# One piece of the experts' weights per pair of heads on GpSimd, and the table scatters at a round's end

## The chip, the cores and the metric

One core of a Trainium2 chip runs the whole program. The metric is device time in microseconds (us). The kernel before takes 1369.67 us, the median of 3 runs (1366.39 to 1370.58). What is read below comes from one profiled execution of it.

## What is computed

For 8 sequences of 512 tokens with 256 features each:

```
x = x + attention(cond(x))          # cond: one linear layer per sequence, its weights chosen by itok
x = x + ffn(cond2(x))               # cond2: wide layer + LoRA, relu, back to 256
attention: 16 heads of 16 features, causal mask, softmax, output product
ffn:       8 experts; a gate, the best 2 of 8 per token; each expert is
           256 -> 512 -> gelu -> 512 -> gelu -> 256, with biases
```

The work of the change is the preparation of the experts' weights: 8 experts, each 128 partitions of 4096 numbers (w1, w2 and w3 side by side). The matmuls of the last stage want each weight as two float32r numbers, a high part and the rest. GpSimd makes these two parts while attention runs and writes them to device memory, from where they are loaded before each expert's turn.

## The kernel before

The program has two stages. The first is a loop of nine rounds, counted here from 0. Round b computes the attention of sequence b (rounds 0 to 7) and the cond2 layer and the gate of sequence b-1 (rounds 1 to 8), and it gives the tokens of an earlier sequence their slots in a table sorted by expert. The second stage walks over 71 tiles of 128 gathered rows, expert by expert.

Each engine has its own program, written out in order; semaphores join them, and no engine reorders. A round of attention has an opening (the projections) and 34 steps. A pair of heads takes three steps: scores of a third of the tiles each, and five steps later the transposed scores `st`, of which ScalarE takes the exponential into `probs_t`. On the diagonal tiles GpSimd must then zero what the mask forbids: this is a "triangle", done with two `affine_select` instructions after the second third (u = 1) and two after the last third (u = 2) of every pair (`allowed`). Eight pairs of heads make four quads, and for each quad TensorE multiplies `probs_t` with the values `v_sb`. This product, called pv here, waits until GpSimd has done both triangles of the quad's second pair:

```
pe.wait_ge(s_pmask, 2 * (b * PAIRS + 2 * (quad + 1)))
```

Between triangles GpSimd works on the weights, in 64 pieces of 128 x 512 numbers (256 KB), eight per round after four at the start. `load_piece` waits until both stores of the piece before have landed (there is one buffer `w_rest`) and issues the load. `split_piece` waits for the load, copies to `w_high` (float32r), subtracts it from `w_rest`, and issues the two stores to `wsplit`. Four pieces of a round stand inside the pairs: the load behind the triangles of an even pair, the split behind those of the next. The other four stand one behind the other after the last pair. `put` scatters 128 token numbers per instruction into the table `id_table` in device memory, eight instructions a sequence; inside the pairs of round b, two behind each split, those of sequence b-3.

After the eight rounds GpSimd scatters what is left, and the sorted table is read back before the second stage begins.

Of the kernel before, what the change touches and what calls it, by code (L numbers as in the profile page):

```python
# [28 lines left out]
B, S, D = 8, 512, 256  # L29
# [14 lines left out]
NE = 8  # L44
# [10 lines left out]
PUTS = 2 * TB  # L55
# [8 lines left out]
W_PIECES = W_ALL // W_PIECE  # L64
# [4 lines left out]
PAIRS = HEADS // 2  # L69
# [50 lines left out]
LORA_STEPS = {14: (0, 1), 17: (1, 2), 20: (2, 3), 23: (3, 4)}  # L120
LOW_STEPS = {15: (0, 1), 18: (1, 2), 24: (2, 3)}
BASE_AT = {0: 0, 1: 1, 2: 2, 3: 3, 15: 4, 16: 5, 18: 6, 19: 7}
IN_STEPS = PAIRS // 2
FIRST_PIECES = 4


# [106 lines left out]
def build_kernel(nc, xT, x_cond_w, x_cond_b, itok, wq, wk, wv, wo, wi_t, wo_t, lora_at, lora_wb, lora_ao, lora_bo, lora_bt, wf_t,  # L233
# [9 lines left out]
    with outer:  # L243
# [3 lines left out]
        def sem(name):  # L247
            return outer.enter_context(nc.semaphore(name))
# [207 lines left out]
        s_pads = sem("s_pads")  # L456
        s_tile_c = sem("s_tile_c")
        s_hots = sem("s_hots")
        s_put = sem("s_put")
# [33 lines left out]
        def drained(eng, name, rd):  # L493
            i, k = rd.plan[name]
            eng.wait_ge(free[i], rd.start(i, k + 2))
# [216 lines left out]
        def _(pe):  # L712
# [151 lines left out]
            def turn(rd):  # L864
# [9 lines left out]
                for step in range(STEPS):  # L874
# [7 lines left out]
                    if score is not None:  # L882
                        g, u = score
                        if u == 0:
                            drained(pe, ("qs", g), rd)
                            drained(pe, ("ks", g), rd)
                        for half in range(2):
                            n = ("s", g, u, half)
                            vacant(pe, n, rd)
                            for c, (_, cols) in enumerate(query_tiles(u)):  # L890
                                mm(at(n, rd)[:, cols.stop - P:cols.stop], id_b[:, :], mask_b[:, :], start=(c == 0),
                                   stop=False, skip_group_check=True)
                        for c, (i, cols) in enumerate(query_tiles(u)):
                            for half in range(2):
                                n, r = ("s", g, u, half), STRIP * half
                                ins = mm(at(n, rd)[:, cols], q_sb[r:r + STRIP, g, i * P:(i + 1) * P],
                                         k_sb[r:r + STRIP, g, 0:(i + 1) * P], start=False, stop=True,
                                         skip_group_check=True)
                                if c == len(SCORE_CHUNKS[u]) - 1:
                                    done(ins, n, rd)  # L900
# [161 lines left out]
        def _(act):  # L1062
# [80 lines left out]
            def turn(rd):  # L1143
# [19 lines left out]
                for step in range(STEPS):  # L1163
                    if b is None:
                        for n_fill, piece in rd.fillers(step):
                            take(rd, n_fill, piece)
                        continue
                    _, late, m, quad, _, _ = work_at(step)
                    if late is not None:
                        g, u = late  # L1170
# [27 lines left out]
                    if p is None and step in BASE_AT:  # L1198
                        if step == 0:
                            act.wait_ge(s_mid, 16 * N_MID)  # L1200
                        if BASE_AT[step] == BASE_PIECES // 2:
                            drained(act, ("wg", 0), rd)
                        high, _, raw = base_piece(BASE_AT[step])
                        nc.scalar.copy(high, raw).then_inc(s_base_high, 1)
# [392 lines left out]
        def _(pool):  # L1597
# [3 lines left out]
            def allowed(rd, g, u, tiles):  # L1601

                drained(pool, ("st", g, u, 1), rd)
                at_0, at_1 = (PT_AT[kb] // P for kb in tiles)
                for half in range(2):
                    blocks = probs_t[:, (2 * g + half) % PT_SLOTS, :].rearrange("p (n c) -> p n c", c=P)
                    diag = blocks[:, at_0:at_1 + 1:at_1 - at_0, :]
                    ins = nc.gpsimd.affine_select(diag, diag, [[0, 2], [1, P]], ALU.is_ge, 0.0, base=0,  # L1608
                                                  channel_multiplier=-1)
                ins.then_inc(s_pmask, 1)  # L1610

            def load_piece(n):

                b, piece = divmod(n, W_PIECES)
                cols = slice(piece * W_PIECE, (piece + 1) * W_PIECE)
                if n:
                    pool.wait_ge(s_wsplit, n * 32)
                pool.dma_start(w_rest[:, :], w_all[b:b + 1, :, cols].rearrange("o p n -> (o p) n")).then_inc(s_wpiece, 16)

            def split_piece(n):  # L1620

                b, piece = divmod(n, W_PIECES)
                cols = slice(piece * W_PIECE, (piece + 1) * W_PIECE)
                pool.wait_ge(s_wpiece, 16 * (n + 1))
                nc.gpsimd.tensor_copy(w_high[:, :], w_rest[:, :]).then_inc(s_whigh, 1)  # L1625
                pool.wait_ge(s_whigh, n + 1)
                nc.gpsimd.tensor_tensor(w_rest[:, :], w_rest[:, :], w_high[:, :].bitcast(F32), ALU.subtract  # L1627
                                        ).then_inc(s_wlow, 1)
                pool.wait_ge(s_wlow, n + 1)
                for part, src in enumerate((w_high[:, :].bitcast(F32), w_rest[:, :])):  # L1630
                    pool.dma_start(wsplit[b:b + 1, :, part, cols].rearrange("o p n -> (o p) n"), src  # L1631
                                   ).then_inc(s_wsplit, 16)

            def put(q, first, last):

                if q < 0:
                    return
                if first == 0:
                    pool.wait_ge(s_put, q + 1)
                    if q == 0:  # L1640
                        pool.wait_ge(s_pads, 16)
                for i in range(first, last):
                    t, c = divmod(i, 2)
                    nc.gpsimd.indirect_dma_start(  # L1644
                        id_table, bass.IndirectOffsetOnAxis(ap=slot_id[:, q % 2, c, t:t + 1], axis=0),
                        route_sb[:, 2 * NE + q * TB + t:2 * NE + q * TB + t + 1], None,
                        bounds_check=NE * CAP - 1, oob_is_err=False).then_inc(s_id_put[q % 2], 16)
# [4 lines left out]
            for b in range(B):  # L1652
                rd = Round(b)
                for g in range(PAIRS):
                    allowed(rd, g, 1, (0, 3))
                    allowed(rd, g, 2, (1, 2))
                    n = FIRST_PIECES + b * W_PIECES + g // 2
                    if g % 2 == 0:
                        load_piece(n)
                    else:  # L1660
                        split_piece(n)
                        put(b - 3, g // 2 * PUTS // 4, (g // 2 + 1) * PUTS // 4)
                for k in range(W_PIECES - IN_STEPS):
                    n = FIRST_PIECES + b * W_PIECES + IN_STEPS + k
                    if n < NE * W_PIECES:
                        load_piece(n)
                        split_piece(n)

            for q in range(B - 3, B):
                put(q, 0, PUTS)  # L1670
            pool.wait_ge(s_block, 1)
            for landed in s_id_put:
                pool.wait_ge(landed, 16 * PUTS * (B // 2))
# [148 lines left out]
```

## Time and profile before

| what | value |
| --- | --- |
| median of 3 runs | 1369.67 us |
| the profiled execution, whole | 1383.24 us |
| its span, first to last instruction | 1380.9 us |
| TensorE matmuls busy | 1267.6 us, 92% |
| VectorE, ScalarE, GpSimd busy | 796.8, 641.9, 610.1 us |
| mean granted clock of TensorE | 0.949 |
| rounds of attention | about 30 to 815 us |
| second stage | about 890 us to the end |

The profiled execution took 13.6 us longer than the median of the runs. Busy time is an average over two different stages; the first is the one that the change touches. What matters there is which instruction TensorE waited for, and how long GpSimd took from one piece to the next.

### The profile page before, as it was taken

To read this page: it belongs to the slowest core of one execution; us is meant where nothing else is said; L and a number is where in the kernel's file an instruction comes from. 1 tells how busy PE (TensorE), PEld (TensorE's weight loads), DVE (VectorE), ACT (ScalarE), POOL (GpSimd) and SP (SyncE) were. 2 spreads that over 40 slices of the span, in tenths; PEclk is the share of its full clock that TensorE was granted. 3 is DMA by queue.
4 is the path that set the end of the run, shared out by engine and by line. 5 is a ranking of instruction groups with operands and counts; after the bars stand their busy time and mean duration, and the time that the engine had idled before them with its cause. 6 is when DMAs were issued, how large, how long until landed. Compare 5 with 4: busy or idle time off the path is not lost.

```text
span 1380.9 us, 26539 instructions
## 1 busy us (share of the span) xinstructions
PE 1267.6 (92%) x8129; PEld 943.5 (68%) x8130; DVE 796.8 (58%) x1845; ACT 641.9 (46%) x1230; POOL 610.1 (44%) x929
## 2 busy tenths in 40 slices
PE   5888999999999999899999878199999999999997
PEld 3545666666656656566666557188888888888886
DVE  3564765666657656567666644255555555555553
ACT  4364564564654645554655632033433333334332
POOL 2333443443463563553544562334445444544442
PEclk9568999999999999999999989599999999999999
DMA  7112313313334434333333459286552225352221
GB/s 282 62 46 77 127 55 123 117 50 132 103 64 114 105 85 93 111 65 114 115 73 108 78 80 132 44 300 202 162 175 44 42 38 174 55 163 35 42 26 11
DMA packets 64973, 138.78 MB, mean 101 GB/s; under 512 B 13283, under 2 KB 35302, under 8 KB 64626
## 3 DMA queue, kind: packets, MB, share of 16 engines
q0 software_dynamic: 31072, 67.47, 20.5%
q1 hardware_dynamic: 33826, 70.32, 17.8%
q8 instruction: 46, 0.75, 0.3%
q14 instruction: 29, 0.24, 0.1%
HBM read 88.20 MB, written 51.54 MB: 101 GB/s over the span
## 4 chain that ended last, share of the span: by engine, by line
PE 62%; DMA 17%; POOL 8%; ACT 5%; issue 4%; DVE 4%; POOLq 0%; SPq 0%; DVEq 0%; ACTq 0%
PE bank L717 56%; DMA w_rest<-in_w_all 11%; DMA wsplit<-w_rest 6%; PE bank L1001 4%; POOL w_rest L1627 3%; ACT probs_t L1177 2%; DVE nmax L1433 2%; POOL id_table L1644 1%; ACT q_sb L1184 1%; POOL w_high L1625 1%; POOL wsplit L1631 1%; PE bank L993 1%; POOL probs_t L1608 1%; DMA id_table<-route_sb,slot_id 1%; ACT ot_sb L1193 0%
## 5 line engine op out<-in xcount | busy, mean ns | idle before, releaser
L1433 DVE TENSOR_REDUCE nmax<-bank 128x1 f32<-128x512 f32 (+3 forms) x512 | 221.0, 483 | 121.1 <-PE bank L717 119.6
L1177 ACT ACTIVATE probs_t<-bank 128x512 f32<-128x512 f32 (+1 forms) x384 | 181.2, 525 | 116.0 <-PE bank L717 115.7
L1215 ACT ACTIVATE g<-z 128x512 f32<-128x512 f32 x142 | 89.8, 632 | 268.6 <-DVE z L1559 268.6
L717 PE MATMUL bank<-wst,g1t_high 128*128 x568 | 182.1, 402 | 0.9 <-DVE g1t_low L1544 0.9
L1697 POOL DMA_INDIRECT out<-y_sb,sid x71 | 114.3, 1610 | 144.1 <-DVE y_sb L1580 58.9
L1608 POOL TENSOR_SCALAR_AFFINE_SELECT probs_t<-probs_t 128x256 f32<-128x256 f32 x256 | 98.0, 411 | 151.5 <-ACT probs_t L1177 151.1
L1559 DVE TENSOR_TENSOR z<-bank,b_sb 128x512 f32<-128x512 f32 x142 | 98.1, 691 | 66.9 <-PE bank L717 56.3
L717 PE MATMUL bank<-q_sb,k_sb 64*128 64x512 f32 (+3 forms) x512 | 92.8, 397 | 24.6 <-ACT probs_t L1177 15.4
L717 PEld LDWEIGHTS bank<-wst,g1t_high 128*128 128x128 f32 x568 | 101.5, 188 | 19.2 <-issue 1.1
L717 PE MATMUL bank<-wst,g2t_high 128*128 x568 | 110.2, 292 | 1.5 <-DVE g2t_low L1544 1.5
L717 PE MATMUL bank<-wst,g1t_low 128*128 x284 | 111.1, 391 | 0.0
L1625 POOL CAST w_high<-w_rest 128x512 fp32r<-128x512 f32 x64 | 39.8, 622 | 156.7 <-DMA w_rest<-in_w_all 156.6
L1687 POOL DMA_INDIRECT xg<-hrows,gid x69 | 73.1, 1060 | 59.2 <-POOL gid L1684 59.2
L717 PE MATMUL bank<-probs_t,v_sb 128*32 128x512 f32 (+3 forms) x1024 | 92.7, 511 | 6.2 <-POOL probs_t L1608 6.1
L717 PE MATMUL bank<-wst,xgt_high 128*128 x284 | 95.9, 419 | 1.3 <-DVE xgt_low L1544 1.2
L717 PE MATMUL bank<-k_sb,q_sb 64*128 64x512 f32 (+3 forms) x512 | 93.6, 403 | 0.0
L717 PEld LDWEIGHTS bank<-wst,g2t_high 128*128 128x128 f32 x568 | 86.9, 189 | 1.8 <-issue 1.7
L1001 PE MATMUL bank<-id_f,g 128*128 128x128 f32 x568 | 85.4, 273 | 2.4 <-ACT g L1215 2.2
L717 PEld LDWEIGHTS bank<-q_sb,k_sb 64*128 64x128 f32 x512 | 49.3, 197 | 54.5 <-ACT probs_t L1177 18.9
L1644 POOL DMA_INDIRECT id_table<-route_sb,slot_id x64 | 65.6, 1025 | 45.5 <-issue 33.4
L1627 POOL TENSOR_TENSOR w_rest<-w_rest,w_high 128x512 f32<-128x512 f32 x64 | 83.3, 1301 | 5.5
L717 PE MATMUL bank<-mask_b,id_b 128*128 128x128 bf16 x512 | 73.9, 231 | 12.1 <-DVE nmax L1433 10.7
(209 smaller groups left out, 2875.2 us busy)
## 6 DMA issues: line engine op xcount, KB each, us to landing
wst<-wsplit SPq DMA_DIRECT2D x8, 4096.0 KB, 14.2
w_rest<-in_w_all POOLq DMA_DIRECT2D x64, 256.0 KB, 3.0
wsplit<-w_high POOLq DMA_DIRECT2D x64, 256.0 KB
wsplit<-w_rest POOLq DMA_DIRECT2D x64, 256.0 KB
hrows<-h_sb SPq DMA_DIRECT2D x8, 528.0 KB, 9.3
x_in<-in_xT SPq DMA_DIRECT2D x8, 512.0 KB, 5.1
wb_raw<-in_lora_wb SPq DMA_DIRECT2D x8, 512.0 KB, 3.7
x1t<-in_xT SPq DMA_DIRECT2D x8, 512.0 KB, 4.2
```

What stands on the lines that cost most here:

```text
L717: return nc.tensor.matmul(*a, **k)
L1001: ins = nc.tensor.transpose(bank[bt][:, k * P:(k + 1) * P], g[:, k * P:(k + 1) * P], id_f[:, :])
L1177: taken(nc.scalar.activation(probs_t[:, (2 * g + half) % PT_SLOTS, S * u:S * u + width], at(n, rd)[:, 0:width], ACT.Exp), n, rd)
L1215: nc.scalar.activation(g[:, :], z[:, :], ACT.Gelu).then_inc(s_g, 1)
L1433: ins = V.tensor_reduce(nmax[:, g % 2, half, i:i + 1], at(n, rd)[:, cols], AX.X, ALU.max, negate=True)
L1559: V.tensor_tensor(z[:, :], bank[bl][:, :], bias[:, bass.ds(e, 1), :].rearrange("p o n -> p (o n)"), ALU.add).then_inc(s_z, 1)
L1608: ins = nc.gpsimd.affine_select(diag, diag, [[0, 2], [1, P]], ALU.is_ge, 0.0, base=0, channel_multiplier=-1)
L1625: nc.gpsimd.tensor_copy(w_high[:, :], w_rest[:, :]).then_inc(s_whigh, 1)
L1627: nc.gpsimd.tensor_tensor(w_rest[:, :], w_rest[:, :], w_high[:, :].bitcast(F32), ALU.subtract).then_inc(s_wlow, 1)
L1644: nc.gpsimd.indirect_dma_start(id_table, bass.IndirectOffsetOnAxis(ap=slot_id[:, q % 2, c, t:t + 1], axis=0), route_sb[:, 2 * NE + q * TB ...
L1687: nc.gpsimd.indirect_dma_start(xg[:, buffer, :], None, hrows, bass.IndirectOffsetOnAxis(ap=gid[:, 0:1], axis=0), bounds_check=B * S - 1, o ...
L1697: nc.gpsimd.indirect_dma_start(out_rows, bass.IndirectOffsetOnAxis(ap=sid[:, 0:1], axis=0), y_sb[:, buffer, :], None, bounds_check=B * S - ...
```

## The change

Every pair of heads now has one piece: the load stands between its two triangles and the split behind both. No piece is left for the end of a round. The scatters leave the pairs and stand together at the round's end, eight in a row, and they are those of sequence b-2 instead of b-3. Loads, splits, stores and scatters keep their number, size and buffers, and every wait in them stays. Round 7 has pieces in its first four pairs only.

```diff
-IN_STEPS = PAIRS // 2
...
-            def put(q, first, last):
+            def put(q):
 
                 if q < 0:
                     return
-                if first == 0:
-                    pool.wait_ge(s_put, q + 1)
-                    if q == 0:
-                        pool.wait_ge(s_pads, 16)
-                for i in range(first, last):
+                pool.wait_ge(s_put, q + 1)
+                if q == 0:
+                    pool.wait_ge(s_pads, 16)
+                for i in range(PUTS):
...
                 for g in range(PAIRS):
+                    n = FIRST_PIECES + b * W_PIECES + g
                     allowed(rd, g, 1, (0, 3))
-                    allowed(rd, g, 2, (1, 2))
-                    n = FIRST_PIECES + b * W_PIECES + g // 2
-                    if g % 2 == 0:
-                        load_piece(n)
-                    else:
-                        split_piece(n)
-                        put(b - 3, g // 2 * PUTS // 4, (g // 2 + 1) * PUTS // 4)
-                for k in range(W_PIECES - IN_STEPS):
-                    n = FIRST_PIECES + b * W_PIECES + IN_STEPS + k
                     if n < NE * W_PIECES:
                         load_piece(n)
+                    allowed(rd, g, 2, (1, 2))
+                    if n < NE * W_PIECES:
                         split_piece(n)
-
-            for q in range(B - 3, B):
-                put(q, 0, PUTS)
+                put(b - 2)
+
+            for q in range(B - 2, B):
+                put(q)
```

The instructions of the other engines keep their order. On GpSimd, two pairs of heads inside round 3 read so before (AFFINE_SELECT is the triangle, here both of a pair in one row, `w_rest` the piece being loaded and split, `id_table` the table):

```order
L1608 AFFINE_SELECT probs_t<-probs_t 128x2x128 x4
L1618 DMA w_rest<-in_w_all 128x512
L1608 AFFINE_SELECT probs_t<-probs_t 128x2x128 x4
L1625 CAST w_high<-w_rest 128x512
L1627 TENSOR_TENSOR w_rest<-w_rest,w_high 128x512
L1631 DMA wsplit<-w_high 128x512
L1631 DMA wsplit<-w_rest 128x512
L1644 DMA id_table<-route_sb,slot_id 32768x1 x2
```

Here one pair of heads of the changed kernel in the same place, up to the first triangle and the load of the next pair (its lines are lower by one):

```order
L1607 AFFINE_SELECT probs_t<-probs_t 128x2x128 x2
L1617 DMA w_rest<-in_w_all 128x512
L1607 AFFINE_SELECT probs_t<-probs_t 128x2x128 x2
L1624 CAST w_high<-w_rest 128x512
L1626 TENSOR_TENSOR w_rest<-w_rest,w_high 128x512
L1630 DMA wsplit<-w_high 128x512
L1630 DMA wsplit<-w_rest 128x512
```

A piece took two pairs, with four triangle pairs around it, and takes one pair now; between the stores of a piece and the load of the next there stands only the first triangle of a pair.

At the end of a round GpSimd had this before, behind the last two scatters (the first of four such pieces is shown):

```order
L1644 DMA id_table<-route_sb,slot_id 32768x1 x2
L1618 DMA w_rest<-in_w_all 128x512
L1625 CAST w_high<-w_rest 128x512
L1627 TENSOR_TENSOR w_rest<-w_rest,w_high 128x512
L1631 DMA wsplit<-w_high 128x512
L1631 DMA wsplit<-w_rest 128x512
```

And the end of a round of the changed kernel, from the last split to the first triangle of the next round:

```order
L1624 CAST w_high<-w_rest 128x512
L1626 TENSOR_TENSOR w_rest<-w_rest,w_high 128x512
L1630 DMA wsplit<-w_high 128x512
L1630 DMA wsplit<-w_rest 128x512
L1642 DMA id_table<-route_sb,slot_id 32768x1 x8
L1607 AFFINE_SELECT probs_t<-probs_t 128x2x128 x2
```

The four pieces have left the round's end, and eight scatters stand there.

## Rows read from the trace of the kernel before

**Rows 1.** The page: busy time by engine, and the chain that ended last.

```profile
PE 1267.6 (92%) x8129; PEld 943.5 (68%) x8130; DVE 796.8 (58%) x1845; ACT 641.9 (46%) x1230; POOL 610.1 (44%) x929
...
PE 62%; DMA 17%; POOL 8%; ACT 5%; issue 4%; DVE 4%; POOLq 0%; SPq 0%; DVEq 0%; ACTq 0%
```

**Rows 2.** Waits: engine, line, released by: us in total, times, longest.

```profile
PE bank L717 <- POOL probs_t L1608: 6.1, 2, 5.0
```

**Rows 3.** Timeline of PE, the products pv: start, length, instruction [idle before].

```profile
65.14 4.49 PE L717 MATMUL bank<-probs_t,v_sb 128*32 128x512 f32 x32
116.68 2.36 PE L717 MATMUL bank<-probs_t,v_sb 128*32 128x512 f32 x32
171.28 2.36 PE L717 MATMUL bank<-probs_t,v_sb 128*32 128x512 f32 x32
269.27 2.36 PE L717 MATMUL bank<-probs_t,v_sb 128*32 128x512 f32 x32
282.97 2.36 PE L717 MATMUL bank<-probs_t,v_sb 128*32 128x512 f32 x32
311.10 2.36 PE L717 MATMUL bank<-probs_t,v_sb 128*32 128x512 f32 x32
567.93 4.11 PE L717 MATMUL bank<-probs_t,v_sb 128*32 128x512 f32 x32 [5.00 <-POOL probs_t L1608]
765.88 4.06 PE L717 MATMUL bank<-probs_t,v_sb 128*32 128x512 f32 x32 [1.09 <-POOL probs_t L1608]
810.17 2.36 PE L717 MATMUL bank<-probs_t,v_sb 128*32 128x512 f32 x32
```

**Rows 4.** Timeline of POOL, triangles of rounds 2, 3 and 5 (first two, last, first, late).

```profile
258.16 0.76 POOL L1608 TENSOR_SCALAR_AFFINE_SELECT probs_t<-probs_t 128x256 f32<-128x256 f32 x2 [3.84 <-ACT probs_t L1177]
259.67 0.77 POOL L1608 TENSOR_SCALAR_AFFINE_SELECT probs_t<-probs_t 128x256 f32<-128x256 f32 x2 [0.75 <-ACT probs_t L1177]
308.77 0.77 POOL L1608 TENSOR_SCALAR_AFFINE_SELECT probs_t<-probs_t 128x256 f32<-128x256 f32 x2 [1.39 <-ACT probs_t L1177]
354.55 0.76 POOL L1608 TENSOR_SCALAR_AFFINE_SELECT probs_t<-probs_t 128x256 f32<-128x256 f32 x2 [4.44 <-ACT probs_t L1177]
566.30 1.48 POOL L1608 TENSOR_SCALAR_AFFINE_SELECT probs_t<-probs_t 128x256 f32<-128x256 f32 x4
```

**Rows 5.** Timeline of POOL, one whole piece at the end of round 3.

```profile
430.72 0.54 POOL L1618 DMA_DIRECT2D w_rest<-in_w_all  x1 [2.37 <-DMA wsplit<-w_rest]
433.71 0.62 POOL L1625 CAST w_high<-w_rest 128x512 fp32r<-128x512 f32 x1 [2.45 <-DMA w_rest<-in_w_all]
...
436.55 0.54 POOL L1631 DMA_DIRECT2D wsplit<-w_rest  x1
439.45 0.54 POOL L1618 DMA_DIRECT2D w_rest<-in_w_all  x1 [2.36 <-DMA wsplit<-w_rest]
```

**Rows 6.** The chain in order of time: start, us, what; pieces at round ends.

```profile
430.72 2.93 DMA w_rest<-in_w_all
...
649.62 3.56 DMA w_rest<-in_w_all
...
450.74 5.56 DMA w_rest<-in_w_all
...
747.69 2.63 DMA wsplit<-w_rest
...
758.32 5.07 DMA wsplit<-w_rest
```

**Rows 7.** Windows: busy (count) of PE, PEld, DVE, ACT, POOL; clock; DMA share, GB/s.

```profile
567.90:572.00 4.10, 4.07 (x33) 1.54 (x34) 0.00 (x0) 0.00 (x0) 2.81 (x4) 0.56 0.03 13
269.30:271.60 2.30, 2.30 (x35) 0.95 (x34) 1.03 (x2) 1.09 (x2) 1.40 (x4) 1.00 0.60 228
```

**Rows 8.** Timeline of POOL: the first scatter of sequences 5 and 6, after round 7.

```profile
818.12 0.98 POOL L1644 DMA_INDIRECT id_table<-route_sb,slot_id  x1 [0.30 <-issue]
...
842.94 0.98 POOL L1644 DMA_INDIRECT id_table<-route_sb,slot_id  x1 [14.54 <-issue]
```

## The prediction

> **What bounds the kernel now.** I read the page first: TensorE's matmuls fill 92% of the span, and GpSimd only 44% [rows 1]. By that average GpSimd has time to spare. The chain that ended last says something else: 25% of it is DMA and GpSimd [rows 1], and in rounds 3 to 6 its pieces are the loads and stores of the experts' weights [rows 6]. So the waits came next. TensorE itself waited for triangles twice, 6.1 us in all [rows 2]; that is little, but it is the one place where GpSimd can hold TensorE, and the longest such wait is 5.0 us.
>
> Then the timelines. A round's pace is read from the products pv. Round 2 is undisturbed: the first triangle starts at 258.16, that of the next round at 354.55, so a round lasts 96.39 us if only TensorE sets its pace [rows 4]. From the first pv of round 1 (171.28) to that of round 7 (765.88) the six rounds take 594.60 us [rows 3], 16.3 us more than 6 x 96.39 = 578.3. Most of that is seen at 567.93: pv had waited 5.00 us for triangles that stood behind the pieces left at a round's end [rows 3, 4].
>
> How long does a piece take? From one load to the next, with GpSimd doing nothing else: 430.72 to 439.45, that is 8.73 us [rows 5]. The reader is to see how little of it is work. The load lands 2.93 us after its issue [rows 6]; cast, subtraction and the issue of both stores take GpSimd until 437.09; then it waits 2.36 us for the stores to land. It is a ring through one buffer, `w_rest`, and it cannot be shorter than the legs in it.
>
> How long does a pair of heads take? In round 2 the last triangle starts at 308.77 and the second one at 259.67 [rows 4]: seven pairs in 49.1 us, 7.0 us each. So one piece per pair is a ring of 8.73 us in a place that is 7.0 us wide. This decides my forecast.
>
> **The change part by part.**
>
> Pieces moved into the pairs. The number of pieces, instructions and bytes is the same, and the triangles now fall into the two waits of the ring: the first one (0.76 us) into the 2.36 us for the stores, the second (0.77 us) into the 2.45 us for the load [rows 4, 5]. They cost the ring nothing, so I keep 8.73 us. But every triangle now stands behind a ring that is slower than the pairs, and pv waits for the triangles. In round 2's times: the first triangle ends at 258.92, the load of piece 0 goes there, that of piece 7 seven rings later at 258.92 + 7 x 8.73 = 320.03; its issue (0.54) and the last triangle (0.77) end at 321.34. In rows 3 and 4 a late pv starts 0.15 us behind its triangle (566.30 + 1.48 = 567.78, pv at 567.93). So the fourth pv starts at 321.49 instead of 311.10 [rows 3]: **10.4 us** later. What follows it in the round is all behind it on TensorE, in order, so nothing gives this back. Queued behind the waiting GpSimd are its own triangles; who waits for these is TensorE, and behind TensorE, ScalarE and VectorE.
>
> Contention. At the start of a round SP loads and stores for the sequence, on the same 16 DMA engines. The trace shows pieces that met these: loads of 3.56 to 5.56 us against 2.93, +0.6 to +2.6, and a store of 5.07 against 2.63, +2.4 [rows 6]. In the changed kernel only the first piece of a round lies there. I take **1.5 us** a round, near the middle of the load's; the bounds are 0 and 2.6 + 2.4 = 5.1 us.
>
> The clock. A pv that began after an idle TensorE took 4.11 us instead of 2.36, with a granted clock of 0.56 in that stretch against 1.00, that is near the 1.2 GHz level instead of 2.4 [rows 3, 7]; after only 1.09 us of waiting it took 4.06 [rows 3]. The stalls of the second and third pv slow these too, but there the ring sets the next start anyway. Only the fourth counts: 4.11 - 2.36 = **1.75 us** a round; bounds 0 and 1.75.
>
> The Trainium skill, page "TensorE: Matmul & The Clock Gate" (Part 1: The HAM clock gate), says that an idle array is passed only half its clock pulses until it has been busy again. The trace agrees in direction (0.56) but pv took 1.74 times as long, not twice; by the page alone the term would be 2.36 instead of 1.75 us, some 4 us more in all.
>
> Sum for rounds 1 to 6: 10.4 + 1.5 + 1.75 = 13.6 us on 96.39, a round of 110.0; six of them 660.2 against the 594.6 measured: **+65.6**. The 16.3 us that the old order lost are thereby credited: the pieces at a round's end, which made the first triangles late, are gone.
>
> Round 7 has four pieces. Its second pv needs three rings: 3 x 8.73 + 1.5 + 0.54 + 0.77 + 0.15 = 29.15 us after the first triangle instead of 282.97 - 258.92 = 24.05, with the slow clock 6.85 later. Its first pv is at 8.73 + 2.96 = 11.69 instead of 269.27 - 258.92 = 10.35. From first to fourth pv that is 311.10 - 269.27 = 41.83, + 6.85 - 1.34 = 47.3, against 810.17 - 765.88 = 44.29 before [rows 3]: **+3.1**. The first pv of round 1 comes the same 1.34 late: **+1.3**.
>
> Round 0: TensorE is slower there. From its first to its fourth pv are 51.5 us [rows 3], and six rings are 52.4. The 0.9 us lie within the 1.56 us that the last triangle of round 2 is ahead of its pv (309.54 to 311.10). Cost 0; if that lead is missing, 0.9.
>
> Scatters. One takes 0.98 us with 0.30 before it [rows 8]; eight take about 10.5 us. They follow the last split, which ends some 5 us behind the last triangle, so GpSimd is free some 16 us behind it, and the next round's first triangle comes 354.55 - 309.54 = 45 us behind it [rows 4]. That gap, in which TensorE does the opening of the next round, hides them; without it they would cost at most their 10.5 us a round. Their absence from the pairs is already in the ring. They are those of sequence b-2 now, whose slots VectorE gives at step 27 of the same round; the last triangle belongs to step 28, so this wait should be over when GpSimd comes to it, and behind it stand only the next round's triangles with the same gap. The trace has this case once: the first scatter of sequence 5, behind the last split of round 7, waited 0.30 us [rows 8]. At the program's end nothing moves: the scatters of sequence 5 still follow round 7, and those of sequence 6 come only after another 14.54 us of waiting [rows 8].
>
> The Trainium skill, page "DMA: Bandwidth & Descriptors" (Anatomy of one DMA), speaks against pieces in such a ring: a DMA from GpSimd costs a fixed 2.0 us, mostly until the write is confirmed, plus its bytes at 436 GB/s. For 256 KB that is an estimate of 2.6 us. The store of 2.63 agrees [rows 6]; the load of 2.93 is longer. With 2.6 for the load the ring would be 8.4 us and the sum some 15 us smaller. The measured load decides.
>
> Total: 65.6 + 3.1 + 1.3 = **+70 us**. The profiled execution took 1383.24 us, which would become 1453. The median of the runs is 13.6 us below it; the change in waits should be the same there, so 1369.67 + 70 = **1440 us**.
>
> **The rivals.**
>
> The round's end decides (faster). If the pieces were hidden inside the pairs, only the relief would be left: rounds of 96.39, -16.3 us, and a round 7 of 41.8 instead of 44.3, -2.5: 1351 us. For it speaks that the chain of rounds 3 to 6 runs through these pieces, and that GpSimd is idle more than half the time. Against it: the ring would have to be at most (311.10 - 258.92 - 1.46) / 7 = 7.2 us. With the issue and work on GpSimd (430.72 to 439.45 less 2.45 and 2.36) at 3.9 us, the two landings would have to wait 3.3 us together where the shortest shown is 4.8.
>
> Every piece meets other traffic (slower than forecast). If each load took the 3.56 us of the lightest disturbed row instead of 2.93, seven rings are 4.4 us longer, six rounds 26 us, round 7 some 2: 1468 us. For it: stores and loads of the pieces now fall closer to TensorE's and SP's other work at every pair. Against it: by the code SP's transfers stand at a round's start and end, and away from them a load took 2.93.
>
> The change not doing what it says would be a ring that lets the next load go before the stores land; the wait stands unchanged in `load_piece`, so I give it nothing of its own.
>
> **How the numbers follow.** Forecast 0.84; every piece disturbed 0.11; the round's end decides 0.05. Within the forecast the least is no contention and no slow clock: 6 x 10.4 - 16.3 = +46, round 7 +1, so 1417; the most is 5.1 us of contention a round, +95, 1465. I give 1412 to 1465: the low end leaves 5 us for legs that are a little shorter, the high end takes in most of the second rival. A measurement of this kernel can tell some 0.3%, 4 us, from no change. Faster 0.05 from the first rival; within 4 us 0.01; slower 0.94.
>
> **What would show it.** In the changed profile the loads of the pieces stand 8.7 us or more apart through all pairs of rounds 1 to 6; GpSimd waits for DMA there and hardly for ScalarE; TensorE waits for triangles ahead of the second, third and fourth pv of each round, 2 to 4 us each, with a lower granted clock behind (two rings, 17.5 us, against two pairs, 14.0 us, less what a slow pv takes); the first pv of successive rounds stand about 110 us apart; the second stage is as long as before. I am wrong if pv stands some 14 us apart, as in round 2 (41.83 / 3), or if the loads stand closer than 8.5 us.

## The result, and the profile after

The changed kernel takes 1452.41 us, the median of 4 runs (1449.42 to 1463.83), against 1369.14 us before beside it: a ratio of 1.0626, 95% interval 1.0567 to 1.0686. It is slower by 83 us; 70 were forecast. The profiled execution of the changed kernel took 1452.51 us, 69.3 us more than that of before (1383.24).

The page of the changed kernel, busy time by engine and the chain that ended last (compare [rows 1]):

```profile
PE 1294.1 (89%) x8129; PEld 958.3 (66%) x8130; DVE 789.3 (54%) x1845; ACT 641.3 (44%) x1230; POOL 610.9 (42%) x929
...
PE 61%; DMA 19%; POOL 9%; issue 5%; DVE 3%; ACT 3%; POOLq 0%; SPq 0%; DVEq 0%; ACTq 0%
```

GpSimd's busy time does not tell the loss: it works as long as before (610.9 us against 610.1), with as many instructions. TensorE's tells a part: its matmuls take 26.5 us more (1294.1 against 1267.6) with as many instructions, 16.5 of them in pv (109.2 against 92.7), at a mean granted clock of 0.932 instead of 0.949. The other part is in the waits (engine, line, released by: us in total, times, longest):

```profile
PE bank L716 <- POOL probs_t L1607: 55.0, 26, 4.8
```

These were 6.1 us in 2 waits [rows 2]. Here is round 2 on GpSimd, from the fifth to the sixth ring (compare [rows 5]; a triangle now stands in each of the two waits):

```profile
318.70 0.56 POOL L1617 DMA_DIRECT2D w_rest<-in_w_all  x1 [1.59 <-DMA wsplit<-w_rest]
319.27 0.77 POOL L1607 TENSOR_SCALAR_AFFINE_SELECT probs_t<-probs_t 128x256 f32<-128x256 f32 x2
321.75 0.74 POOL L1624 CAST w_high<-w_rest 128x512 fp32r<-128x512 f32 x1 [1.71 <-DMA w_rest<-in_w_all]
322.57 1.27 POOL L1626 TENSOR_TENSOR w_rest<-w_rest,w_high 128x512 f32<-128x512 f32 x1
324.14 0.56 POOL L1630 DMA_DIRECT2D wsplit<-w_high  x1 [0.30 <-POOL w_rest L1626]
324.69 0.54 POOL L1630 DMA_DIRECT2D wsplit<-w_rest  x1
325.24 0.78 POOL L1607 TENSOR_SCALAR_AFFINE_SELECT probs_t<-probs_t 128x256 f32<-128x256 f32 x2
327.61 0.56 POOL L1617 DMA_DIRECT2D w_rest<-in_w_all  x1 [1.59 <-DMA wsplit<-w_rest]
```

The two triangles have no wait for ScalarE in front of them: their data was there already. GpSimd waits only for its own load (1.71 us) and its own stores (1.59 us), and the ring is 8.91 us long. And this is what TensorE makes of it, the second to fourth pv of the same round (compare [rows 3]):

```profile
302.63 4.28 PE L716 MATMUL bank<-probs_t,v_sb 128*32 128x512 f32 x32 [4.29 <-POOL probs_t L1607]
320.18 4.04 PE L716 MATMUL bank<-probs_t,v_sb 128*32 128x512 f32 x32 [1.00 <-POOL probs_t L1607]
337.84 2.36 PE L716 MATMUL bank<-probs_t,v_sb 128*32 128x512 f32 x32 [2.32 <-POOL probs_t L1607]
```

The three stand 17.6 us apart, two rings; in [rows 3] four pv took 41.8 us, some 14 us each. From the first pv of round 1 to that of round 7 the six rounds take 660.4 us (175.44 to 835.84), 65.8 more than before.

The round's end has become empty. Last scatter of round 2, first triangle of round 3:

```profile
352.15 0.98 POOL L1642 DMA_INDIRECT id_table<-route_sb,slot_id  x1 [0.30 <-issue]
381.30 0.76 POOL L1607 TENSOR_SCALAR_AFFINE_SELECT probs_t<-probs_t 128x256 f32<-128x256 f32 x2 [28.17 <-ACT probs_t L1176]
```

GpSimd waits 28.17 us for TensorE and ScalarE, after having held them up for the whole of the pairs.

### The profile page after: what moved, and what is told of

The parts are those of the page before. It is cut to its first block, busy times and chain, and to the rows that moved or that the text cites. A ratio compares the mean times of both kernels' runs of the same rounds, so it can differ in the third digit from the quotient of the medians.

```text
span 1450.3 us, 26539 instructions
## 1 busy us (share of the span) xinstructions
PE 1294.1 (89%) x8129; PEld 958.3 (66%) x8130; DVE 789.3 (54%) x1845; ACT 641.3 (44%) x1230; POOL 610.9 (42%) x929
## 4 chain that ended last, share of the span: by engine, by line
PE 61%; DMA 19%; POOL 9%; issue 5%; DVE 3%; ACT 3%; POOLq 0%; SPq 0%; DVEq 0%; ACTq 0%
PE bank L716 55%; DMA w_rest<-in_w_all 10%; DMA wsplit<-w_rest 9%; PE bank L1000 4%; POOL w_rest L1626 4%; POOL w_high L1624 2%; POOL wsplit L1630 2%; DVE nmax L1432 1%; ACT probs_t L1176 1%; PE bank L992 1%; POOL probs_t L1607 1%; ACT q_sb L1183 1%; POOL id_table L1642 0%; DMA id_table<-route_sb,slot_id 0%; DMA bc_sb<-in_cond_b 0%
## 5 line engine op out<-in xcount | busy, mean ns | idle before, releaser
L716 PE MATMUL bank<-probs_t,v_sb 128*32 128x512 f32 (+3 forms) x1024 | 109.2, 584 | 55.0 <-POOL probs_t L1607 55.0
L716 PEld LDWEIGHTS bank<-probs_t,v_sb 128*32 128x32 f32 x1024 | 42.4, 137 | 123.7 <-issue 120.9
L716 PE MATMUL bank<-wst,xgt_high 128*128 x284 | 96.8, 422 | 1.1 <-DVE xgt_low L1543 1.1
```

Of the source, the lines that this page charges most:

```text
L716: return nc.tensor.matmul(*a, **k)
```

## The experiments

All times of a row in the table at the end of this section are from runs beside the kernel before on one chip; "six rounds" is the time from the first pv of round 1 to that of round 7 in the profiled execution. The runs beside a kernel before of 1378.61 us come from one chip, those beside 1387.05 us from another, and the third measurement of the kernel before from a third.

**The kernel before once more.** No edit.

> The kernel before, unchanged, profiled a second time. Its first profiled execution took 1383.24 us, 13.6 us over the median of its other runs, while the profiled execution of the changed kernel lay on its median. If those 13.6 us belonged to that one execution (triangles that came late after the pieces at a round's end), this profiled one is at 1367 to 1372 us and the first pv of rounds 4 and 5 waits less than the 5.0 us seen there; the six rounds from the first pv of round 1 to that of round 7 take about 581 us instead of 594.6. If profiling adds them to this kernel, the profiled one is again at about 1383. Timed ratio 1.00 by both.

Measured: 1377.11 us (1370.98 to 1381.42), ratio 0.9993 (0.9969 to 1.0016) to runs of 1378.61 us. The profiled execution took 1381.42 us, six rounds 591.8. So the first expectation fell, although its longest wait for triangles was 2.3 us instead of 5.0; and the second is not shown either, as the other runs of this set reach 1382.42 us. The kernel before differs between sets of runs.

**The scatters moved alone.** Pieces as before, scatters as in the change:

```diff
                     else:
                         split_piece(n)
-                        put(b - 3, g // 2 * PUTS // 4, (g // 2 + 1) * PUTS // 4)
...
+                put(b - 2, 0, PUTS)
 
-            for q in range(B - 3, B):
+            for q in range(B - 2, B):
```

> One part of the change alone: the table scatters stand at a round's end as those of sequence b-2, and the pieces stay as before (four inside the pairs, four at the round's end). Theory of the ring (one piece takes 8.73 us in a pair of 7.0 us, and that alone costs): pairs unhurt, the fourth pv some 42 us after the first in every round; at the round's end four rings and eight scatters end some 49 us behind the last triangle against 45 us of gap, so first triangles 0 to 4 us late: 1362 to 1376 us. Rival (the scatters at the round's end, or the wait for the slots of the same round, cost the time): most of the 83 us stay, about 1440.

Measured: 1404.88 us (1387.22 to 1409.38), ratio 1.0208 (1.0162 to 1.0254): 26 us slower, so neither figure. The profiled execution was the fastest of the five, 1387.22 us, so it shows only a part of that: its six rounds are 5 to 8 us longer than those of the kernel before. Its timeline of GpSimd at the start of round 3 shows what I had left out:

```profile
358.36 0.97 POOL L1644 DMA_INDIRECT id_table<-route_sb,slot_id  x1 [0.30 <-issue]
359.34 1.48 POOL L1608 TENSOR_SCALAR_AFFINE_SELECT probs_t<-probs_t 128x256 f32<-128x256 f32 x4
360.77 0.60 POOL L1618 DMA_DIRECT2D w_rest<-in_w_all  x1
361.38 1.49 POOL L1608 TENSOR_SCALAR_AFFINE_SELECT probs_t<-probs_t 128x256 f32<-128x256 f32 x4
376.32 0.61 POOL L1625 CAST w_high<-w_rest 128x512 fp32r<-128x512 f32 x1 [13.45 <-DMA w_rest<-in_w_all]
```

The triangles are only a little late, as expected. But the load of the round's first piece, right behind eight scatters, takes 15.5 us (360.77 to 376.32) instead of 2.93, GpSimd waits for it, and the next triangles stand behind that wait; the second pv of this round comes 23.2 us after the first, 9.5 us later than in round 2. But TensorE hardly waited for triangles in this run. These are three rows of its waits (engine, line, released by: us in total, times, longest; the SP row is from the queue's own list) and two of the chain that ended last:

```profile
PE bank L717 <- POOL probs_t L1608: 2.8, 2, 2.1
SPq L651 <- DMA out<-x_sb: 80.5, 7, 16.6
ACT at_cat L1076 <- DMA ao_raw<-in_lora_ao: 13.1, 5, 5.1
...
655.48 17.89 DMA out<-x_sb
674.78 4.10 DMA ao_raw<-in_lora_ao
```

SP stores the output `x_sb` while the scatters run. It waited 80.5 us for these stores to land, against 35.2 in the kernel before, and only then could it load the LoRA weights (`ao_raw`), for which ScalarE waited; in the kernel before ScalarE never waited for them. In rounds 1 and 2, with no scatters ahead, the first LoRA load goes out 5.5 and 8.0 us before the first pv, in round 3 it goes out 3.6 us behind it. From 351 to 357 us, with scatters under way, the DMA engines were busy for 0.80 of the time and moved 63 GB/s; in the same place of the kernel before (352 to 357 us) it was 0.72 and 213 GB/s. The eight scatters cost little by their issue; they cost by the transfers that are slow while they run, on SP's queue as on GpSimd's.

**The pieces moved alone.** The changed kernel with the scatters left inside the pairs:

```diff
                     if n < NE * W_PIECES:
                         split_piece(n)
-                put(b - 2)
+                    if g % 2:
+                        put(b - 3, g // 2 * PUTS // 4, (g // 2 + 1) * PUTS // 4)
```

> The other part alone: one piece per pair as in the changed kernel, but the scatters stay inside the pairs, two behind every second split. Theory of the ring: at least the 1452 of the changed kernel; and since the load behind two scatters landed after some 8 to 10 us before, instead of 2.93, four rings of each of the rounds 3 to 7 grow by some 4 to 6 us: 5 rounds x 20 us more, about 1530 (1490 to 1560). Rival (the scatters' new place costs): about 1370.

Measured: 1526.62 us (1525.45 to 1532.86), ratio 1.1099 (1.1049 to 1.1149). TensorE's waits for triangles, and a load behind two scatters in round 3:

```profile
PE bank L717 <- POOL probs_t L1608: 129.4, 24, 12.4
```

```profile
396.83 1.01 POOL L1644 DMA_INDIRECT id_table<-route_sb,slot_id  x1 [0.30 <-issue]
397.84 0.80 POOL L1608 TENSOR_SCALAR_AFFINE_SELECT probs_t<-probs_t 128x256 f32<-128x256 f32 x2
398.89 0.59 POOL L1618 DMA_DIRECT2D w_rest<-in_w_all  x1 [0.26 <-DMA wsplit<-w_rest]
399.50 0.77 POOL L1608 TENSOR_SCALAR_AFFINE_SELECT probs_t<-probs_t 128x256 f32<-128x256 f32 x2
408.81 0.61 POOL L1625 CAST w_high<-w_rest 128x512 fp32r<-128x512 f32 x1 [8.54 <-DMA w_rest<-in_w_all]
```

That load takes 9.9 us. The rounds without scatters (1 and 2) last 107.7 and 111.6 us from first pv to first pv, those with them 122.3 to 129.1. So the pieces alone, in the rounds without scatters, cost what the change costs (108.7 to 113.1 us a round there), and scatters left inside the pairs would cost some 74 us more (1526.62 against 1452.41).

**The scatters behind the loads.** The kernel before, with one line moved:

```diff
                         load_piece(n)
+                        put(b - 3, g // 2 * PUTS // 4, (g // 2 + 1) * PUTS // 4)
                     else:
                         split_piece(n)
-                        put(b - 3, g // 2 * PUTS // 4, (g // 2 + 1) * PUTS // 4)
```

> The kernel before with one edit: the two scatters inside the pairs stand behind the load of the even pair instead of behind the split of the odd one, so that the load goes out ahead of them. If the loads were slow because they stood behind the scatters, loads inside the pairs of rounds 3 to 7 land after some 3 us again, the last split of a round is earlier, and first triangles of rounds 4 and 5 are on time: 1352 to 1364 us. If the scatters only add GpSimd's issue time, 1366 to 1372.

> The kernel before with its scatters behind the loads instead of ahead of them, a second time, with more rounds. If the gain is the queue in front of the loads, 0.990 to 0.996 of the kernel before again, and no more spread between runs than there.

Measured: 1367.91 us (1365.9 to 1373.82), ratio 0.9933 (0.9902 to 0.9963); the second time 1369.04 us (1366.34 to 1373.29), ratio 0.9877 (0.9851 to 0.9903). The first value lies above the 1364 us forecast, but the kernel before beside it was 9 us above the one that the forecast started from; the ratios agree with it, the second one lying just below the 0.990 to 0.996 expected. The second spreads over 6.9 us, the kernel before beside it over 12.7. In round 3:

```profile
399.80 0.56 POOL L1618 DMA_DIRECT2D w_rest<-in_w_all  x1
400.67 1.02 POOL L1644 DMA_INDIRECT id_table<-route_sb,slot_id  x1 [0.30 <-issue]
401.99 1.01 POOL L1644 DMA_INDIRECT id_table<-route_sb,slot_id  x1 [0.30 <-issue]
403.82 0.76 POOL L1608 TENSOR_SCALAR_AFFINE_SELECT probs_t<-probs_t 128x256 f32<-128x256 f32 x2 [0.83 <-ACT probs_t L1177]
405.97 0.77 POOL L1608 TENSOR_SCALAR_AFFINE_SELECT probs_t<-probs_t 128x256 f32<-128x256 f32 x2 [1.39 <-ACT probs_t L1177]
406.68 0.61 POOL L1625 CAST w_high<-w_rest 128x512 fp32r<-128x512 f32 x1
```

The cast waits for no load, and the triangles wait for ScalarE again; TensorE waits for none of them. All rounds are 96.2 to 98.1 us, and by its ratio this is the fastest of the complete kernels here.

**The changed kernel again, without its loads, and with six pieces in the pairs.**

> The changed kernel once more, beside the experiments. The kernel before took 1369 us in the first set of runs and 1379 in the second. If the ring sets the changed kernel's pace, its time hardly depends on what made the kernel before differ: 1447 to 1460 us, rounds of 108.5 to 111 us between first pv.

Measured: 1456.99 us (1453.99 to 1461.56), while the kernel before beside it took 1387.05 us: ratio 1.0514 (1.0477 to 1.0551), 70 us slower. Six rounds 665.6 us. As expected, the changed kernel hardly moves (1452, 1457) where the kernel before moves by 18 us (1369, 1387); four of its six rounds are in the range expected, two take 113 us.

```diff
-                pool.dma_start(w_rest[:, :], w_all[b:b + 1, :, cols].rearrange("o p n -> (o p) n")).then_inc(s_wpiece, 16)
+                if n < FIRST_PIECES:
+                    pool.dma_start(w_rest[:, :], w_all[b:b + 1, :, cols].rearrange("o p n -> (o p) n")).then_inc(s_wpiece, 16)
...
-                pool.wait_ge(s_wpiece, 16 * (n + 1))
+                pool.wait_ge(s_wpiece, 16 * min(n + 1, FIRST_PIECES))
```

> The changed kernel without the loads of all pieces but the first four (it splits what is left in the buffer, so the experts' weights are not the reference's). Every cast, subtraction, store, wait for stores, triangle and scatter stays where it is. The ring then lacks its load: 8.73 - 2.99 = 5.74 us, less than the 7.0 us of a pair. Theory of the ring: TensorE waits for no triangle, rounds of 96 to 98 us, 1355 to 1372 us. Rival (GpSimd's work in the pairs, its stores, or the scatters at the round's end cost the time): above 1420.

Measured: 1371.59 us (1366.39 to 1376.78), ratio 0.9878 (0.9844 to 0.9912), six rounds 590.1 us (96.8 to 99.1 each). The waits of TensorE for triangles are gone from its list. In round 2, with the ring's load leg missing, cast follows cast in 6.2 us (277.99 to 284.22), and ScalarE is waited for again:

```profile
277.99 0.61 POOL L1625 CAST w_high<-w_rest 128x512 fp32r<-128x512 f32 x1
...
281.60 0.77 POOL L1607 TENSOR_SCALAR_AFFINE_SELECT probs_t<-probs_t 128x256 f32<-128x256 f32 x2 [0.24 <-ACT probs_t L1176]
283.51 0.77 POOL L1607 TENSOR_SCALAR_AFFINE_SELECT probs_t<-probs_t 128x256 f32<-128x256 f32 x2 [1.14 <-DMA wsplit<-w_rest]
284.22 0.61 POOL L1625 CAST w_high<-w_rest 128x512 fp32r<-128x512 f32 x1
```

GpSimd does the same arithmetic, stores, triangles and scatters in the same order; only a leg of the ring is gone, and the whole loss with it.

```diff
-                    n = FIRST_PIECES + b * W_PIECES + g
+                    n = FIRST_PIECES + b * W_PIECES + g - g // 4
+                    here = g % 4 < 3 and n < NE * W_PIECES
                     allowed(rd, g, 1, (0, 3))
-                    if n < NE * W_PIECES:
+                    if here:
                         load_piece(n)
                     allowed(rd, g, 2, (1, 2))
-                    if n < NE * W_PIECES:
+                    if here:
                         split_piece(n)
+                for k in range(6, W_PIECES):
+                    n = FIRST_PIECES + b * W_PIECES + k
+                    if n < NE * W_PIECES:
+                        load_piece(n)
+                        split_piece(n)
                 put(b - 2)
```

> The changed kernel with six pieces of a round in the pairs (none in the fourth and the eighth pair) and two at the round's end, ahead of the scatters. Theory of the ring: the delay gathers over three rings only, 3 x 8.73 against 3 x 7.0 us, and is given back in the pair without a piece; the second pv comes some 4 us late and the fourth hardly later: rounds of about 100 to 102 us, time 10 to 25 us above the kernel before beside it, 1385 to 1405. Rival (the pieces' work in the pairs costs in proportion to their number): half of the 83 us stay for two of four added pieces, 1410 to 1425.

Measured: 1406.53 us (1394.88 to 1410.31), ratio 1.0151 (1.0117 to 1.0185), 19 us above the kernel before beside it and just above the 1405 expected; six rounds 610.9 us, 101.8 each. The second pv waits some 2 us for triangles in every round, the fourth in one of the six.

```profile
PE bank L716 <- POOL probs_t L1607: 20.3, 13, 2.6
```

Two of four added pieces taken back remove 50 of 70 us. That is no proportion; it is a ring that falls behind for three pairs and catches up in the fourth.

**The kernel before a third time.** No edit.

> The kernel before, profiled a third time. Its times differ between sets of runs (1369, 1379, 1387 us), those of the kernel with its scatters behind the loads do not (1368, 1369). If the differences lie in how late the pieces make the triangles, the six rounds from the first pv of round 1 to that of round 7 differ between profiles by about as much as the whole time does (594.6 us at 1383, 591.8 at 1381), and the second stage is the same within 2 us. If they lie elsewhere, the six rounds are alike.

Measured: 1381.19 us (1377.12 to 1390.17). The profiled execution took 1383.04 us, six rounds 591.9. It tells nothing apart: all three profiled executions of the kernel before lie between 1381 and 1383 us, and none at 1369.

| kernel | median us | before beside it | ratio (95%) | six rounds us |
| --- | --- | --- | --- | --- |
| changed | 1452.41 | 1369.14 | 1.0626 (1.0567 to 1.0686) | 660.4 |
| changed, again | 1456.99 | 1387.05 | 1.0514 (1.0477 to 1.0551) | 665.6 |
| pieces moved alone | 1526.62 | 1378.61 | 1.1099 (1.1049 to 1.1149) | 725.4 |
| scatters moved alone | 1404.88 | 1378.61 | 1.0208 (1.0162 to 1.0254) | 600.0 |
| six pieces in pairs | 1406.53 | 1387.05 | 1.0151 (1.0117 to 1.0185) | 610.9 |
| changed, no loads | 1371.59 | 1387.05 | 0.9878 (0.9844 to 0.9912) | 590.1 |
| scatters behind loads | 1367.91 | 1378.61 | 0.9933 (0.9902 to 0.9963) | 584.9 |
| the same again | 1369.04 | 1387.05 | 0.9877 (0.9851 to 0.9903) | 583.2 |
| before | 1377.11 | 1378.61 | 0.9993 (0.9969 to 1.0016) | 591.8 |
| before, third time | 1381.19 | 1379.84 | 1.0011 (0.9973 to 1.0049) | 591.9 |

## Why the prediction was right, and where it missed

**The ring.** Right, and shown from three sides: its legs stand in the timeline at the lengths forecast, without its load the loss is gone, and with a pair left free in every four most of it is gone. Seven rings take 62.7 to 66.3 us in rounds 1 to 6, 63.8 on average, against the 7 x 8.73 = 61.1 forecast. Of the waits ahead of pv, those of the third were mostly shorter (0.4 to 2.4 us) than the 2 to 4 us forecast.

**Contention.** Mis-sized: 63.8 - 61.1 = 2.7 us a round where the sum had 1.5. The first ring of a round is 9.9 us on average, 1.2 more than 8.73, as argued; the other 1.5 us lie in single later rings (in round 3 one of 9.92 and one of 11.08), where I had put none. In these two GpSimd stood idle for 2.67 and 3.89 us ahead of the next load, which waits for the stores, instead of some 1.6; why is not shown. The lightest of the rows behind this term was read wrongly: the load of 3.56 us ran from 649.62 to 653.18 us, and SP issued nothing between 624 and 654 us.

**The clock.** Mis-sized the other way. The sum charged 1.75 us for every fourth pv. Four of the six took 2.36 us, among them one behind 2.32 us of waiting; only the two behind 4.79 and 3.04 us were slow:

```profile
228.50 2.36 PE L716 MATMUL bank<-probs_t,v_sb 128*32 128x512 f32 x32 [1.87 <-POOL probs_t L1607]
449.84 4.05 PE L716 MATMUL bank<-probs_t,v_sb 128*32 128x512 f32 x32 [4.79 <-POOL probs_t L1607]
559.87 3.67 PE L716 MATMUL bank<-probs_t,v_sb 128*32 128x512 f32 x32 [3.04 <-POOL probs_t L1607]
```

That is (1.69 + 1.31) / 6 = 0.5 us a round. The granted clock was 0.54 in one such stretch (302.6 to 306.9) and 1.00 at 337.8. Nor does a slow pv need a late triangle. In the kernel before, the third pv of round 1 waited for none and took 3.98 us at a granted clock of 0.59, behind a wait of TensorE for ScalarE:

```profile
199.06 0.57 PE L717 MATMUL bank<-q_sb,k_sb 64*128 64x128 f32 x4 [1.33 <-ACT probs_t L1177]
199.56 3.98 PE L717 MATMUL bank<-probs_t,v_sb 128*32 128x512 f32 x32
```

The two wrong terms cancel: 1.2 us too little and 1.25 too much. The 660.4 us of the six rounds against 660.2 forecast are therefore partly luck.

**The 16.3 us credited.** The prediction says that most of them are seen at 567.93 and that pieces left at a round's end cause them. The round that ends there is 7.2 us longer than 96.39, less than half of the 16.3. And the pieces at a round's end were late themselves, because loads behind two scatters were slow, inside the pairs and in the first piece at the round's end. Here is one of each of the round that ends at 567.93, from the chain that ended last in the kernel before:

```profile
502.68 8.22 DMA w_rest<-in_w_all
518.27 10.90 DMA w_rest<-in_w_all
```

With the scatters behind the loads, and the pieces at the round's end as before, TensorE waits for no triangle and the six rounds take 584.9 us, 9.7 less. Of the 6.6 us that are left, nearly all lie in four rounds of 98 us whose third pv is slow. The sum does not suffer, as the ring gives the length of the whole round; the rival "the round's end decides" took its 16.3 us from this reading.

**Round 7 and the ends.** From first to fourth pv of round 7 45.2 us against 47.3 forecast; its second pv was late as expected, and the fourth almost on time. The first pv of round 1 came 4.2 us late against 1.3 forecast, and the first to fourth pv of round 0 took 53.9 us instead of 51.5. That can't be laid to the ring: in the other profiles of these two kernels the same stretch takes 48.8 and 53.5 (before) and 49.1 us (changed). Between round 7 and the second stage, where no change was forecast, 3.2 us are saved: the reading of the sorted table waits 4.74 us for the last scatters instead of 7.70. The second stage is as long as before, 495.4 us against 493.7. On the profiles it adds up to 69.3 us against the 70 forecast; that these agree so well is luck, as single terms missed by 2 to 3 us either way.

**From the profile to the median: the step that failed.** "The median of the runs is 13.6 us below it; the change in waits should be the same there." It was not: the profiles differ by 69, the medians by 83 us in the first set and by 70 in the later one. The profiled execution of the changed kernel lies on its own median, 1452.51 against 1452.41 us, so that nothing was to be taken off, and 1440 us was 12 us too low. The kernel before takes 1369 to 1387 us from set to set, the changed one 1452 and 1457, the one with its scatters behind the loads 1368 and 1369. So the difference between sets seems to belong to the kernel before, in a part that both other kernels lack; loads behind scatters inside the pairs are such a part. But the sets also come from different chips, no profile of a 1369 us execution was to be had, and the cause stays open.

**Scatters.** Costing their new place at nothing was right for this kernel, but the reason given was too narrow. I weighed their issue, 10.5 us, against the gap. The scatters moved alone show what the gap covers beside it: the transfers that they slow. In the changed kernel the last scatter of round 2 ends 25 us before SP stores its output (378.81). With four pieces in the same gap the scatters coincide with that store and the LoRA weights behind it come late; that kernel lost 26 us, of which its profile shows 5 to 8. The wait for the slots of the same round cost 0.30 us, as forecast. The other rivals fell: nothing was hidden in the pairs, and there was no general disturbance, the ring's mean of 63.8 / 7 = 9.1 us lying below the 9.4 of that rival.

The Trainium skill, page "DMA: Bandwidth & Descriptors" (Anatomy of one DMA), states a fixed cost and a rate, from which the prediction estimated 2.6 us for a piece's DMA. The trace agrees for the store, 2.6 us from issue to landing. For the load the measurement decides: 3.0 us, the median over all 64.

## What to carry to other kernels

Before work is spread evenly into the gaps of another engine's rhythm, compare the length of its whole ring (load, work, store, landing of the store, through one buffer) with the period of that rhythm; the busy share of the engine says nothing about it. An in-order engine that does two jobs hands every wait of the one to the other. And small scattered writes cost more than their issue: look at which transfers run at the same time, on other queues too, and who waits for these. Issuing a load ahead of them instead of behind gave 0.7 to 1.2% here, by one line moved.

## What the runs showed that was not expected

A load of 256 KB that lands in 3.0 us by itself took 9.9 us behind two table scatters of 128 numbers and 15.5 us behind eight, though each scatter occupies GpSimd for only 1 us. The Trainium skill, page "DMA: Bandwidth & Descriptors" (Two DMAs through the same engine are not ordered), says that within one queue of one DMA engine descriptors start in order. This agrees with loads that are fast when they go ahead of the scatters. Behind eight scatters the measurement shows more than an order: the load began to move as soon as an undisturbed one, some 1.3 us after its issue, with 156 GB/s from 362 to 363 us, and then went on at 19 GB/s up to 370 us (the undisturbed load of [rows 5] moved 234 GB/s from 432 to 433 us), and SP's store on another queue took up to 17.89 us against a median of 5.4 in the kernel before. So scatters under way slow other transfers while these run; by which mechanism is not shown.

TensorE's granted clock did not fall after every wait of the same length: pv was slow (4.06 us) after 1.09 us of waiting in the kernel before [rows 3] and fast (2.36 us) after 2.32 us in the changed one.
